# A new interleaving of three instruction streams, engine by engine, in a two-layer attention and mixture-of-experts tower

## What was changed

The four strings by which TensorE, ScalarE, VectorE and GpSimd merge the streams are replaced. The steps of each stream, their order within the stream, their waits and their buffers are the same.

```diff
-PE_ORDER = "UUUUUUADDAUAADDAAAAUUAUUUUUAUUUAAUUAADAAUUADADUDAADAAAUDAAAUADAUAUAUADADUAADAUAAAAUAAUUADADAADAAUAADAADUAAUAAADAAAUADADDDADADDDAAA"
-ACT_ORDER = "UUAAAUUUDDUUDAADDUAUAUDAUDAUAUDUDAUAAAUAUAUDADUDUUAADDAAADAUUDADAUADUAAAAUAUAAADAAUAAUAAAUUAAAUAAAAAUDADADADDUADAADAAAAAUUAADDAAA"
-DVE_ORDER = "AUAAUDDUUDADUUUUAAUAAUUAUUUAUUUAAAUADADAUADUAAUAUADUAAAUADADUAAADAAADADAAAAADAAUAUUAUDADAAUDUAAADAAAADAAAAADAADAUDDDUADUUADDDAUAA"
-POOL_ORDER = "AUUUAADADUAAAAADAAUADAUAUDAAAUAAADAADADUDAADADUAUADUAADDADAAAAUUUDUUUUUADDDAUAAAAAADDUAAUUAAADAUAADUAAAADAAADAUUAUDAAAUUUUDUUAAUD"
+PE_ORDER = "UUAUAUUUDUUDDAADAAAAUAUUUUUAUUUAAUUADDAAAUUAADUAADDAADAUAAADAUDAUAUADAAUDUUAAAUAAAAUAAUADADAADAAUAUAADUAADAADAAAAUADDADADDADADDA"
+ACT_ORDER = "AUDAUUUUADUDUAUDADAUAUUDAUDUUUDUADAUAAADAADUADUADUUAADADAAAUAAAUUADAUAAAUAUUAAADDAUADAAAUADUAAAUADADDUDDAAAUAAAAAADAAADAAUAUAAAAD"
+DVE_ORDER = "UAUAUUUUDDADADUUAUAUAAUAUUAAUAUADAAADDADAUAAAAUUUAAADDAAAUADADADAAAAADUAAUAAAADADAUADAAAADUUUAAUUADAUAADAAAAUADADDDUUUUADADUUADDA"
+POOL_ORDER = "DAUDUAUDAUAUUAAAUUUAAADUAAAAAAAAAAUAAUAUDDAUAUDAUUAADUADAAUUDDDUAAAAUDAUUAAADDAADAADUAAUADDUDAUAADUDAUUAADAUUAAAADDUDAUAUAAAADDA"
```

More of the change, by code:

```diff
@@ L68 @@
 AHEAD = 0
-PE_ORDER = "UUUUUUADDAUAADDAAAAUUAUUUUUAUUUAAUUAADAAUUADADUDAADAAAUDAAAUADAUAUAUADADUAADAUAAAAUAAUUADADAADAAUADAADUAAUAAADAAAUADADDDADADDDAAA"
-ACT_ORDER = "UUAAAUUUDDUUDAADDUAUAUDAUDAUAUDUDAUAAAUAUAUDADUDUUAADDAAADAUUDADAUADUAAAAUAUAAADAAUAAUAAAUUAAAUAAAAAUDADADADDUADAADAAAAAUUAADDAAA"
-DVE_ORDER = "AUAAUDDUUDADUUUUAAUAAUUAUUUAUUUAAAUADADAUADUAAUAUADUAAAUADADUAAADAAADADAAAAADAAUAUUAUDADAAUDUAAADAAAADAAAAADAADAUDDDUADUUADDDAUAA"
-POOL_ORDER = "AUUUAADADUAAAAADAAUADAUAUDAAAUAAADAADADUDAADADUAUADUAADDADAAAAUUUDUUUUUADDDAUAAAAAADDUAAUUAAADAUAADUAAAADAAADAUUAUDAAAUUUUDUUAAUD"
+PE_ORDER = "UUAUAUUUDUUDDAADAAAAUAUUUUUAUUUAAUUADDAAAUUAADUAADDAADAUAAADAUDAUAUADAAUDUUAAAUAAAAUAAUADADAADAAUAUAADUAADAAADAAAAUADDADADDADADDA"
+ACT_ORDER = "AUDAUUUUADUDUAUDADAUAUUDAUDUUUDUADAUAAADAADUADUADUUAADADAAAUAAAUUADAUAAAUAUUAAADDAUADAAAUADUAAAUADADDUDDAAAUAAAAAADAAADAAUAUAAAAD"
+DVE_ORDER = "UAUAUUUUDDADADUUAUAUAAUAUUAAUAUADAAADDADAUAAAAUUUAAADDAAAUADADADAAAAADUAAUAAAADADAUADAAAADUUUAAUUADAUAADAAAAUADADDDUUUUADADUUADDA"
+POOL_ORDER = "DAUDUAUDAUAUUAAAUUUAAADUAAAAAAAAAAUAAUAUDDAUAUDAUUAADUADAAUUDDDUAAAAUDAUUAAADDAADAADUAAUADDUDAAUAADUDAUUAADAUUAAAADDUDAUAUAAAADDA"
 assert all(o.count("A") == len(ATT) and o.count("U") == len(UPS) and o.count("D") == len(DOWNS)
```

## What the kernel has to compute

```
h = embedding(x); pad rows zero                    # 128 sequences x 128 tokens, E = 192
h = h + attention(layernorm(h))                    # 12 heads of 16, softmax, out projection
n = layernorm(h)
y = n + attention'(layernorm(n)*g1 + b1)
y = y + gelu(y @ mlp_w1 + b) @ mlp_w2 + b          # hidden 768
m = layernorm(y)*g2 + b2
gates = softmax of the top 2 of 4 logits (m @ gate_w)
for e in range(4): y += gate_e * (gelu(m @ w1[e] + b1[e]) @ w2[e] + b2[e])
h = h + y
```

## The kernel as it stood

| | |
|---|---|
| median of 3 runs | 4286.69 us (4285.42 to 4287.87) |
| profiled execution, own time / span | 4295.07 / 4293.3 us |
| granted TensorE clock, mean | 0.988 |
| TensorE (PE) busy | 4126.5 us, 96% |
| weight loads (PEld) busy | 3508.5 us, 82% |
| VectorE (DVE) busy | 2063.8 us, 48% |
| ScalarE (ACT) busy | 1965.3 us, 46% |
| GpSimd (POOL) busy | 964.0 us, 22% |

### Profiler output for the unedited kernel

One profiled execution on the slowest core, in us unless ns is written; L12 is line 12 of the kernel. 1 busy time (PEld: TensorE's weight loads), 2 busy tenths in 40 slices (PEclk: granted clock), 3 DMA queues, 4 the chain that ended last, 5 costly groups with the idle time before them and its releaser, 6 DMA issues.

```text
span 4293.3 us, 89457 instructions
## 1 busy us (share of the span) xinstructions
PE 4126.5 (96%) x37620; PEld 3508.5 (82%) x37620; DVE 2063.8 (48%) x4784; ACT 1965.3 (46%) x2522; POOL 964.0 (22%) x887
## 2 busy tenths in 40 slices
PE   4799999999999999999999999999999999999998
PEld 4688888888888888888888888888888888888887
DVE  4445545445445445445445445445445455445451
ACT  1245444444454444454444444444444444444442
POOL 1121222122222122222122222122222122221211
PEclk8699999999999999999999999999999999999999
DMA  3000000000000000000000000000000000000000
GB/s 92 5 9 2 9 9 9 8 9 1 9 9 9 9 9 1 9 9 9 9 8 2 9 9 9 9 7 3 9 9 9 9 5 5 9 9 9 9 3 6
DMA packets 40367, 40.33 MB, mean 9 GB/s; under 512 B 12064, under 2 KB 36512, under 8 KB 39968
## 3 DMA queue, kind: packets, MB, share of 16 engines
q1 hardware_dynamic: 33824, 22.03, 1.9%
q0 software_dynamic: 6144, 12.59, 1.1%
HBM read 22.02 MB, written 12.58 MB: 8 GB/s over the span
## 4 chain that ended last, share of the span: by engine, by line
PE 76%; issue 10%; POOL 6%; DVE 5%; DMA 2%; SPq 0%; ACT 0%; POOLq 0%; DVEq 0%; ACTq 0%
PE db L1036 24%; PE att L965 5%; PE att L943 5%; PE u L868 5%; PE ob L977 5%; PE u L869 4%; PE u L875 4%; PE u L872 4%; PE u L878 4%; DMA emb<-in_table,idx 2%; PE ob L983 2%; POOL emb L434 2%; POOL r L465 1%; PE att L895 1%; PE ob L953 1%
## 5 line engine op out<-in xcount | busy, mean ns | idle before, releaser
L1036 PE MATMUL db<-w,hid 128*128 128x192 f32 x7680 | 1400.8, 332 | 41.7 <-DVE xf L764 33.0
L1036 PEld LDWEIGHTS db<-w,hid 128*128 128x128 f32 x7680 | 1238.1, 190 | 127.5 <-DVE xf L764 52.2
L565 ACT ACTIVATE hid<-u,b 128x512 f32<-128x512 f32 x960 | 646.4, 689 | 906.4 <-PE u L878 622.3
L708 DVE TENSOR_REDUCE top<-att 128x12 f32<-128x1536 f32 x256 | 450.0, 1758 | 238.6 <-PE att L943 230.2
L540 ACT ACTIVATE prob<-att 128x1536 f32<-128x1536 f32 x256 | 371.5, 1451 | 352.2 <-PE att L965 351.2
L868 PE MATMUL u<-fa,w_both 128*128 128x512 f32 x960 | 438.0, 456 | 11.7 <-ACT fa L555 10.2
L502 POOL TENSOR_TENSOR xf<-xf,eb 128x192 f32<-128x192 f32 x128 | 75.6, 591 | 1413.3 <-DVE xf L771 1413.3
L771 DVE SCALAR_TENSOR_TENSOR xf<-db,comb,xf 128x192 f32<-128x192 f32 x512 | 211.2, 413 | 368.7 <-PE db L1036 368.4
L872 PE MATMUL u<-fa,w_both 128*128 128x512 f32 x960 | 383.2, 399 | 0.0
L878 PE MATMUL u<-fa,w_tail 128*128 128x512 f32 x960 | 382.7, 399 | 0.0
L869 PE MATMUL u<-fa,w_both 128*128 128x512 f32 x960 | 381.0, 397 | 0.0
(11 more groups left out here) (187 smaller groups left out, 6562.3 us busy)
## 6 DMA issues: line engine op xcount, KB each, us to landing
out<-xf SPq DMA_DIRECT2D x128, 96.0 KB, 1.6
w<-in_exp_w SPq DMA_DIRECT2D x4, 576.0 KB, 9.7
emb<-in_table,idx POOLq DMA_INDIRECT x128
hid<-in_exp_w SPq DMA_DIRECT2D x4, 384.0 KB, 4.3
hid<-in_exp_w SPq DMA_DIRECT2D x8, 192.0 KB, 4.0
w<-in_mlp_w SPq DMA_DIRECT2D x1, 576.0 KB, 7.6
idx<-in_ids SPq DMA_DIRECT2D x32, 2.0 KB, 1.6
hid<-in_qk_w SPq DMA_DIRECT2D x2, 192.0 KB, 5.4
```

Of the source, the lines that this page charges most:

```text
L565: act.activation(hid[:, b % 2, i, :], U[u % 2][:, :], ACT.Gelu, bias=b1[:, b, i:i + 1]).then_inc(gelu_done, 1)
L708: dve.tensor_reduce(top[:, i % 2, :].rearrange("p (j r) -> p j r", j=J)[:, :, D:D + C], A[:, :, 0:CW].rearrange("p j (c n) -> p j c n", c= ...
L1036: mm = pe.matmul(dst, hid[:, b % 2, m, tok], w2[b][:, m, :], start=(m == 0), stop=(m == MH - 1))
```

## A guess before measuring

The prediction took TensorE, busy 96% of the span, as the bound. From 4286.7 us it took off 20.8 us for the hand-over's wait and put changes of kind at zero: 4265.9 us, predicted as 4266, range 4236 to 4298 us.

## On the chip

The kernel needs nearly the same time, 0.41% less.

The changed kernel takes 4268.21 us (median of 6 runs, 4264.08 to 4274.65) against 4286.44 us before (6 runs): ratio 0.9959, 95% interval 0.9946 to 0.9972. It is 18.2 us faster; the forecast was 4266 us in a range of 4236 to 4298.

What follows compares the result with a forecast made beforehand.

Steps and rivals of the forecast that it cites:

- What bounds the kernel: Whole kernel: TensorE bounds it, busy for 96% of the span, with all other engines below half.
- The hand-over's wait goes in full: End of a group: a down projection of about 2 us hides the hand-over's 0.65 us wait for the second out, 20.8 us.
- A product right ahead of the transposes of its result: Risk: transposes directly behind their probability product, some 0.6 us twice a group, 38 us, about 4304 us; slower by over 0.2%: 0.19.
- What a step costs behind another kind of step: TensorE's changes of kind: about 0.2 us each, about as many as before, so zero, with some 19 us either way.
- the lower price of a down projection: TensorE: a down projection takes 2.15 us behind the probability products and 1.95 us otherwise.
- The three MLP down projections that stand together: MLP down projections behind VectorE's eviction: two pairs become three together, two waits in either case, so 33.0 us stay.
- The other engines' strings: Risk: new strings hold VectorE behind an unready step, some 0.6 us twice a group, about 4304 us; slower by over 0.2%: 0.19.

## Looking back

### Why the prediction was right, and where two steps of it were not

The main cause of the 18.2 us: in two parts of a group TensorE's new order puts other work into gaps in which it waited for another engine. The largest net gains are two waits of weight loads of 0.3 us in each group, one for the last gelu and one for a split of transposes; the hand-over's wait, which also went, was paid back at the context's transposes. The last part of a group (from the last probability products to the hand-over) gives 0.47 us in each group and the middle part (between the two layers) 0.35 us; a part around the scores of layer 0 takes back 0.19 us. With the last part alone (and the start of the group, which it needs) changed, the kernel took 4272.6 us, 14 us less than the kernel before; with the middle added 4261.4 us, another 11 us less. A group fell from 129.10 to 128.66 and 128.32 us in these, and to 128.43 us in the change.

**What bounds the kernel: right.** TensorE is busy 96% of the span before and after, and no gain from a lighter load of another engine is to be seen: the change has 62 table loads of 1.28 us less on ScalarE, and the fastest kernel measured, at 4261.4 us, does without that saving.

**The hand-over's wait goes in full, 20.8 us: right as a term.** The hand-over's transposes waited for the last residual addition, and a down projection now stands ahead of them. The wait fell to 0.7 us. Step by step the transposes of the hand-over went from 1.75 to 0.93 us, 26.5 us over 32 groups.

**A product right ahead of the transposes of its result: left out of the sum and named only as the risk, and it came true.** The prediction let it stand for the unlikely case, 0.6 us twice in a group, about 4304 us, which its own range (to 4298) does not hold. It happens once: in the second layer the product of tile 2 and its transposes touch, and these wait for VectorE's copy, 26.5 us in all where it was 5.4; by steps it is 0.78 us in a group, 25 us. That cancels the hand-over, so leaving it out of the sum is the first step that failed. Between the product of tile 2 and the hand-over there are six gaps in which TensorE needs a filler, a step that waits for nothing, and five fillers (an up and four down projections). So when one is put ahead of the hand-over, another gap is left open: in the change all shift, and it is the gap behind that product. With only the last down projection moved, it is the one ahead of the out projection: 1.34 us lost for 0.83 gained, and, with a late start of the next group, 4428.8 us.

**What a step costs behind another kind of step, put at zero with 19 us either way: this is the second step that was off.** The count of letters was nearly right: changes of kind make a group about 0.15 us shorter, 5 us in all. But all that the sum left out beside the two waits above comes to 0.6 us in a group, some 19 us, as much as the whole margin, and most of it was not kinds but waits that the list of TensorE's waits doesn't show, since a weight load waits while the modelled end of the matmul ahead of it covers the gap. Two went:

- The first out projection of layer 0 waits for the second split of its transposes (VectorE, 0.68 us) behind an up projection of 1.05 us, and not behind a down projection of 1.9 us: 1.44 to 1.15 us. (The value projections, ten matmuls of the same shape, take 1.21 us behind an up projection, so of the 0.29 us some 0.06 may be the kind.) With this filler alone exchanged the out projection gained its 0.29 us, but the first transposes of the second layer came too early for VectorE's norm and lost 0.80 us, and the kernel took 4305.4 us; the change has two up projections more ahead of these transposes.
- The first down projection of the last expert takes 2.21 us behind the context's transposes and 1.90 where nothing is awaited. It waits for the last gelu, which stands on ScalarE behind an exp (1.45 us) and a table load. The timeline of ScalarE before, while that down projection runs from 1848.57 on:

```profile
1846.32 1.45 ACT L540 ACTIVATE prob<-att 128x1536 f32<-128x1536 f32 x1 [1.29 <-PE att L965]
1847.79 1.28 ACT L565 ACT_TABLE_LOAD   x1
1849.09 1.26 ACT L565 ACTIVATE hid<-u,b 128x512 f32<-128x512 f32 x2
```

In the change ScalarE's order there is the same, but a probability product stands between, and the wait is gone: weight loads of down projections waited 8.6 us for a gelu before, in 31 groups, and in none after.

A third of this sort came: 0.15 us in a group ahead of a transpose of layer 0's maxima, since VectorE's new string puts an eviction ahead of the subtraction that the transpose waits for.

The prediction also took too wide a reading of the lower price of a down projection, 1.95 us everywhere but behind the probability products. By steps it takes 2.09 us behind any of the attention's 32-row or 32-column matmuls, 2.01 behind an up projection and 1.90 behind transposes.

The Trainium skill ("ScalarE: Activation LUTs", section "What ACT_TABLE_LOAD costs") states 1283 ns for the load; the trace agrees. It also states a drain of about 1.38 us with each load, which this trace doesn't show: the load begins 0.02 us behind the exp, and the gelu 0.02 us behind the load, so here a switch costs 1.32 us.

So the sum of 4266 us came within 2.2 us of the measured time partly by luck. The term that made it up was cancelled by the risk next to it, and about as much came from the term put at zero. By steps, in us in a group: -0.83 (hand-over), +0.78 (context), -0.29 (out projection), -0.31 (last gelu), +0.15 (transpose of the maxima), and about -0.16 in changes of kind, in all -0.66.

**The three MLP down projections that stand together: two waits either way: right.** 33.0 us before, 32.1 after. What the prediction didn't see is what this order, with VectorE's beside it, makes possible. The last down projection of a group now ends 3 us later, so GpSimd's last sum, the gather of the embeddings behind it and VectorE's norm of them are late too. With the last part of the group alone changed, TensorE waited 2.83 us for an eviction that VectorE held behind that norm, the granted clock fell to 0.55 in the stretch after, and the kernel took 4387.2 us. With two evictions put ahead of the norm and the transposes one down projection later it took 4272.6 us. The two were not tried apart.

**The other engines' strings: named, rightly, as a way to the slower side.** In the change itself only the 0.15 us of VectorE's eviction above are of this sort. With TensorE's new string and the three old ones the kernel took 4593.0 us. That is 307 us more than the kernel before, though each of these engines is idle half the time: each does its work in its own order. The Trainium skill ("Perfetto Trace Analysis", section "Tensor Engine Instruction (MATMUL, LD_WEIGHTS)") says that VectorE, ScalarE and GpSimd are strict FIFO. The traces agree: with the last part of the group alone changed, VectorE left a finished down projection for 2.4 us behind a norm that was not ready.

### What to carry to other kernels

Where one engine is busy 96% and the order of its work is the only thing free, count fillers and gaps: a filler put into one gap leaves another open, and its worth is the difference of the two waits, to be read step by step, weight loads included, and not from the list of matmul waits. Move every in-order engine's string along with it, and follow what a later step triggers on the others (here a sum, a gather and a norm of the next group) before taking a gain of half a microsecond. Compare repeating kernels by the length of a group, where the start-up's clock doesn't enter.

### What the runs showed of the hardware that was not expected

- What a step takes on TensorE depends on the kind ahead of it. An up projection takes 1.05 us behind 128x128 transposes, 1.10 behind a down projection, 1.17 behind another up projection and 1.24 behind the 32-row or 32-column matmuls of the attention; a down projection takes 1.90 behind transposes, 2.01 behind an up projection and 2.09 behind the attention's.
- An idle stretch of 3.5 us with 0.67 us of matmuls in it was followed by one of 3.8 us at a granted clock of 0.55. In that run, where only the last part of a group was changed, the wait made 2.4 of the 3.4 us lost at the step, and the lower clock the rest.
- TensorE's busy time in a stretch of 129 us is 126.3 to 126.7 us in both kernels, though the changed kernel does 0.5% more work in it.
